# Edge keys brought to every partition by broadcast DMAs, in a four-layer graph network

## The diff under test

The keys are written once, by one DMA of 24 KB, from the staging tile to a list in DRAM. Four DMAs, each of 1536 keys, read the list back with every partition receiving the whole chunk (768 KB written each); all are issued by GpSimd, the first after the clearing of table 0, the second after that of table 1, the third after that of table 2, the fourth once eight groups have been scattered. `keys` with its 48 transposes is gone; `find_same` reads the keys from SBUF. `fill_rows` handles two steps (eight groups) at once and runs after every second step; the sums of two steps lie side by side in a bank of PSUM.

```diff
--- before.py
+++ after.py
@@ -47,6 +47,8 @@
     STRIPS_0 = N * N // P * CELL // BLANK
     GU = BANK // P
     U_DUPS = G // GU
+    CHUNK = 3
+    U_PAIR = 2
     assert G * GROUP_BITS + LOWEST < 254 and E % P == 0 and N == NT * P and D == 64 and KT == 8
 
     with ExitStack() as ctx:
...
@@ -126,6 +128,15 @@
             + [prob_own[:, :], cells_own[:, 0:NT * N]]
         side = cells_own[:, NT * N:(NT + 1) * N]
         heads_out = [tmp[:, (2 * NT + j) * N:(2 * NT + j + 1) * N] for j in range(2)]
+
+        key_list = nc.dram_tensor("key_list", [E], F32, kind="Internal")
+        key_rows = [tmp[:, 0:CHUNK * BANK], tmp[:, CHUNK * BANK:2 * CHUNK * BANK], cells_own[:, 0:CHUNK * BANK],
+                    tmp[:, 0:CHUNK * BANK]]
+        assert U_DUPS == CHUNK * len(key_rows) and U_DUPS % U_PAIR == 0
+
+        def sums_of(u, units):
+            c = u % U_PAIR * 4 * GU
+            return ps[:, 6 + u // U_PAIR % 2, c:c + 4 * GU * units]
 
         code = [wedge[:, 2, P + j * G:P + (j + 1) * G] for j in range(2)]
         blank = d_act[:, 0:(N * N + P) // P * CELL]
...
@@ -432,7 +444,14 @@
             eng.wait_ge(ids_step, 2)
             eng.tensor_tensor(stage[:, 4 * P:5 * P], stage[:, 4 * P:5 * P], stage[:, P:2 * P],
                               ALU.add).then_inc(ids_flat, 1)
+            eng.wait_ge(ids_flat, 1)
+            eng.dma_start(key_list[:].rearrange("(g p) -> g p", p=P), stage[:, 4 * P:5 * P]).then_inc(keys_out, 16)
             eng.wait_ge(blank_up, 1)
+
+            def fan_keys(c):
+                keys = slice(c * CHUNK * BANK, (c + 1) * CHUNK * BANK)
+                eng.dma_start(key_rows[c], key_list[keys].partition_broadcast(P)).then_inc(keys_in[c], 16)
+
             def clear(c):
                 table = cells[c][:, :].rearrange("(p r) a -> p (r a)", p=P)
                 for j in range(STRIPS_0):
@@ -441,6 +460,9 @@
 
             eng.wait_ge(landed[1], 16 * QUADS)
             clear(0)
+            eng.wait_ge(keys_out, 16)
+            eng.wait_ge(t_up, KT)
+            fan_keys(0)
 
             steps = [0]
 
@@ -475,12 +497,17 @@
             eng.tensor_copy(shares[:, :, 3], w_left[:, :]).then_inc(codes_up, 1)
             eng.wait_ge(codes_up, 1)
             eng.wait_ge(landed[3], 16 * QUADS)
-            for c in range(1, CHAINS):
-                clear(c)
+            clear(1)
+            fan_keys(1)
+            clear(2)
+            fan_keys(2)
 
             for g in range(G):
                 c, turn = g % CHAINS, g // CHAINS
-                eng.wait_ge(rows_up, g // GU + 1)
+                eng.wait_ge(rows_up, g // (U_PAIR * GU) + 1)
+                if g == U_PAIR * GU:
+                    eng.wait_ge(keys_read, CHUNK * GU)
+                    fan_keys(3)
                 if turn:
                     eng.wait_ge(added[c], 16 * turn)
                 else:
@@ -961,22 +988,26 @@
             def find_same(u):
                 if u == 0:
                     eng.wait_ge(small_read, 2)
-                eng.wait_ge(keys_up, u + 1)
+                if u % CHUNK == 0:
+                    eng.wait_ge(keys_in[u // CHUNK], 16)
+                if u >= 2:
+                    eng.wait_ge(shares_up, u - 1)
                 for j in range(GU):
                     g = GU * u + j
-                    eng.scalar_tensor_tensor(same_key[:, u % 2, j, :], ps[:, 6 + u % 2, j * P:(j + 1) * P],
+                    m = u % CHUNK * BANK + j * P
+                    eng.scalar_tensor_tensor(same_key[:, u % 2, j, :], key_rows[u // CHUNK][:, m:m + P],
                                              idx[:, 4, g:g + 1], onward[:, :], ALU.is_equal, ALU.mult,
                                              accum_out=alike[:, g:g + 1]).then_inc(keys_read, 1)
 
             def fill_rows(u):
-                g4 = slice(GU * u, GU * (u + 1))
-                eng.wait_ge(keys_read, GU * (u + 1))
+                g4 = slice(GU * u, GU * (u + U_PAIR))
+                eng.wait_ge(keys_read, GU * (u + U_PAIR))
                 link(eng.tensor_scalar(last_of[:, :], alike[:, g4], 1.0, None, ALU.is_equal))
                 link(eng.scalar_tensor_tensor(moved[:, :], idx[:, 4, g4], outside[:, 0:1], last_of[:, :], ALU.subtract,
                                               ALU.mult))
                 eng.tensor_scalar(place[:, g4], moved[:, :], outside[:, 0:1], None, ALU.add)
-                eng.wait_ge(shares_up, u + 1)
-                sums = ps[:, 6 + u % 2, 0:4 * GU].rearrange("p (g a) -> p g a", a=4)
+                eng.wait_ge(shares_up, u + U_PAIR)
+                sums = sums_of(u, U_PAIR).rearrange("p (g a) -> p g a", a=4)
                 eng.tensor_copy(rows[:, g4, 1], sums[:, :, 0])
                 eng.tensor_reduce(rows[:, g4, 2], sums[:, :, 1:4], mybir.AxisListType.X, ALU.add).then_inc(rows_up, 1)
 
@@ -1068,8 +1099,8 @@
                         flip(u + 3, (u + 3) % SLOTS, 16 * QUADS * ((u + 3) // SLOTS + 1))
                         lo_of_unit(u + 2, (u + 2) % SLOTS)
                         turned_out(L, u, o, o % SLOTS)
-                        if 2 <= u < U_DUPS + 2:
-                            fill_rows(u - 2)
+                        if 3 <= u < U_DUPS + 2 and u % U_PAIR:
+                            fill_rows(u - 3)
                         if 1 <= u <= U_DUPS:
                             find_same(u - 1)
                 elif L == 4:
@@ -1350,24 +1381,14 @@
             small()
             turn(0, range(3, KT), 0)
 
-            def keys(u):
-
-
-                if u >= 2:
-                    eng.wait_ge(rows_up, u - 1)
-                for j in range(GU):
-                    g = GU * u + j
-                    tr = eng.transpose(ps[:, 6 + u % 2, j * P:(j + 1) * P],
-                                       idx[:, 4, g:g + 1].to_broadcast([P, P]), ident[:, :])
-                tr.then_inc(keys_up, 1)
-
-
             def shares_of(u):
                 if u == 0:
                     eng.wait_ge(codes_up, 1)
+                if u >= 2 * U_PAIR and u % U_PAIR == 0:
+                    eng.wait_ge(rows_up, u // U_PAIR - 1)
                 eng.wait_ge(keys_read, GU * (u + 1))
                 for j in range(GU):
-                    mm = eng.matmul(ps[:, 6 + u % 2, 4 * j:4 * j + 4], same_key[:, u % 2, j, :],
+                    mm = eng.matmul(sums_of(u, 1)[:, 4 * j:4 * j + 4], same_key[:, u % 2, j, :],
                                     shares[:, GU * u + j, :], start=True, stop=True)
                 mm.then_inc(shares_up, 1)
 
@@ -1504,8 +1525,6 @@
                         turned_unit(L, u, u % SLOTS, u >= 2, u == 0)
                         if 2 <= u < U_DUPS + 2:
                             shares_of(u - 2)
-                        if 1 <= u <= U_DUPS:
-                            keys(u - 1)
                 elif L == 4:
                     for o in range(KT):
                         turned_unit(L, L * KT + o, o % SLOTS)
```

More of the change, by code:

```diff
@@ L93, in gnn_stack @@
         alike = sb("alike", [P, G])
-        last_of = sb("last_of", [P, GU])
-        moved = sb("moved", [P, GU])
+        last_of = sb("last_of", [P, U_PAIR * GU])
+        moved = sb("moved", [P, U_PAIR * GU])
         w_left = sb("w_left", [P, G])
@@ L242, in gnn_stack @@
         small_read = sem("small_read")
-        keys_up = sem("keys_up")
+        keys_out = sem("keys_out")
+        keys_in = [sem(f"keys_in{c}") for c in range(U_DUPS // CHUNK)]
         keys_read = sem("keys_read")
```

## The computation

```python
# N = 384 nodes, E = 6144 edges
mask = jnp.full((N, N), -jnp.inf, dtype=dtype)
mask = mask.at[src, dst].set(w[edge_type - 1])          # layer 0: the last edge of a cell counts
out = jax.ops.segment_sum(msg, dst, num_segments=n)     # layers 1, 2: sums over edges
W = jnp.zeros((OUTDIM, INDIM)).at[row, col].add(weight) # layer 3: sums over edges
```

## Baseline

| | value |
|---|---|
| time, median of 3 runs | 607.37 us (607.26 to 607.83) |
| profiled execution's own time | 607.16 us |
| its span | 605.3 us |
| PE busy | 582.6 us (96%) |
| DVE busy | 407.0 us (67%) |
| ACT busy | 271.5 us (45%) |
| POOL busy | 220.1 us (36%) |
| chain that ended last: PE | 82% |
| chain that ended last: DVE | 8% |
| granted clock of TensorE | 0.998 |

### One profiled run, no edit

One profiled execution on the slowest core, in us unless ns is written; L12 is line 12 of the kernel. 1 busy time (PEld: TensorE's weight loads), 2 busy tenths in 40 slices (PEclk: granted clock), 3 DMA queues, 4 the chain that ended last, 5 costly groups with the idle time before them and its releaser, 6 DMA issues.

```text
span 605.3 us, 9476 instructions
## 1 busy us (share of the span) xinstructions
PE 582.6 (96%) x3486; PEld 540.9 (89%) x3486; DVE 407.0 (67%) x758; ACT 271.5 (45%) x452; POOL 220.1 (36%) x253
## 2 busy tenths in 40 slices
PE   2999999999999999999999999999989999999996
PEld 1999999999999997778999999888779999888885
DVE  5999996776778668998878643433795333525455
ACT  4533325333354449998245555322364333424211
POOL 5958888875869934666001000000020000000013
PEclk9999999999999999999999999999999999999999
DMA  9997656679985792002546454534153334553002
GB/s 233 293 331 139 123 117 127 126 156 245 251 180 152 128 164 47 2 2 36 110 115 123 107 161 130 168 113 139 36 104 93 114 111 136 163 179 110 2 23 82
DMA packets 109228, 78.24 MB, mean 129 GB/s; under 512 B 46713, under 2 KB 101860, under 8 KB 109184
## 3 DMA queue, kind: packets, MB, share of 16 engines
q1 hardware_dynamic: 95872, 62.21, 38.7%
q0 software_dynamic: 13104, 15.42, 14.3%
q10 hardware_dynamic: 208, 0.03, 0.0%
HBM read 70.68 MB, written 6.96 MB: 128 GB/s over the span
## 4 chain that ended last, share of the span: by engine, by line
PE 82%; DVE 8%; ACT 5%; issue 2%; DMA 1%; SPq 0%; DVEq 0%; ACTq 0%
PE ps L1321 25%; PE ps L1322 25%; PE ps L1323 25%; ACT b_hi L720 2%; DVE b_lo L1025 2%; PE ps L1570 1%; PE ps L1585 1%; DMA x_sb<-in_x_dram 1%; DVE stats L895 1%; PE ps L1360 1%; PE ps L1640 1%; DVE x_sb L1201 1%; DVE ring_lo L891 1%; ACT tmp L713 1%; DVE b_lo L1192 1%
## 5 line engine op out<-in xcount | busy, mean ns | idle before, releaser
L1321 PE MATMUL ps<-a_hi,ring_hi 128*128 128x384 f32 (+1 forms) x352 | 118.6, 337 | 0.6 <-DVE a_lo L938 0.5
L1323 PE MATMUL ps<-a_lo,ring_hi 128*128 128x384 f32 (+1 forms) x352 | 117.8, 335 | 0.0
L1322 PE MATMUL ps<-a_hi,ring_lo 128*128 128x384 f32 (+1 forms) x352 | 117.7, 335 | 0.0
L889 DVE TENSOR_TENSOR ring_lo<-raw,ring_hi 128x1024 fp32r<-128x1024 f32 (+2 forms) x56 | 67.3, 1219 | 54.6 <-ACT ring_hi L595 54.5
L595 ACT ACTIVATE ring_hi<-raw 128x1024 fp32r<-128x1024 f32 (+2 forms) x56 | 57.5, 1047 | 57.7 <-PE ps L1323 57.7
L488 POOL DMA_INDIRECT cells<-rows,place x48 | 74.4, 1550 | 22.2 <-issue 11.8
L891 DVE TENSOR_TENSOR ring_lo<-ps,ring_hi 128x1024 fp32r<-128x1024 f32 x56 | 67.3, 1204 | 4.5 <-ACT ring_hi L600 4.4
L882 DVE STREAM_TRANSPOSE ps<-raw 128x1024 f32<-128x1024 f32 x56 | 70.0, 1251 | 0.5 <-DMA raw<-in_L_gnn_wq_dram 0.2
L1321 PEld LDWEIGHTS ps<-a_hi,ring_hi 128*128 128x128 f32 (+1 forms) x352 | 65.9, 187 | 1.2 <-issue 0.7
L1322 PE MATMUL ps<-ring_hi,d_act 128*128 128x512 f32 (+2 forms) x172 | 66.2, 385 | 0.0
L1322 PEld LDWEIGHTS ps<-a_hi,ring_lo 128*128 128x128 f32 (+1 forms) x352 | 65.9, 187 | 0.1
(11 more groups left out here) (253 smaller groups left out, 1281.1 us busy)
## 6 DMA issues: line engine op xcount, KB each, us to landing
raw<-in_L_gnn_W_dram SPq DMA_DIRECT2D x22, 512.0 KB, 3.7
raw<-in_L_gnn_W_self_dram SPq DMA_DIRECT2D x16, 512.0 KB, 4.4
raw<-in_L_gnn_W_neigh_dram SPq DMA_DIRECT2D x16, 512.0 KB, 4.2
cells<-d_act POOLq DMA_DIRECT2D x24, 192.0 KB, 6.6
raw<-in_L_gnn_wq_dram SPq DMA_DIRECT2D x32, 128.0 KB, 5.5
raw<-in_L_gnn_wiq_dram SPq DMA_DIRECT2D x32, 128.0 KB, 6.2
raw<-in_L_gnn_wk_dram SPq DMA_DIRECT2D x32, 128.0 KB, 2.7
raw<-in_L_gnn_wik_dram SPq DMA_DIRECT2D x32, 128.0 KB, 3.0
```

The costliest lines, as they stand in the source:

```text
L889: eng.tensor_tensor(d, r, as32(h), ALU.subtract).then_inc(w_lo, 1)
L1321: eng.matmul(out_, l[0], r[0], start=first, stop=False)
L1322: eng.matmul(out_, l[1], r[0], start=False, stop=False)
L1323: return eng.matmul(out_, l[0], r[1], start=False, stop=last)
```

## A guess before measuring

TensorE was taken to set the pace beside the first 14 units of weights, at 4.75 us each. From 607.4 us, less 5.9 for transposes, plus 1.8 of stall, it predicted 603.3 us, range 601.0 to 607.4 us.

## On the chip

The edit cost 0.76% of the run time.

The changed kernel takes 611.82 us (median of 6 runs, 610.27 to 613.83) against 607.59 us for the kernel before (6 runs, 607.26 to 608.23). The ratio is 1.0076, with a 95% interval of 1.0060 to 1.0092: it is slower. The profiled execution took 610.27 us, with a span of 608.4 us.

What follows compares the result with a forecast made beforehand.

Steps and rivals of the forecast that it cites:

- what the transposes cost: Beside the first 14 units of weights, removing 12 steps of four key transposes at 0.49 us takes 5.9 us off TensorE's chain.
- VectorE just keeps up: With fills of two steps at once, VectorE needs about 4.2 us to a unit, against 4.26 us for TensorE.
- the price of the broadcasts: Four 768 KB broadcasts behind GpSimd's clears: the first two land some 4 us late, stalling TensorE 1.5 to 2 us.
- how much VectorE can hide: VectorE works two units ahead and hides about 3.5 us of the late landing of the first two broadcasts.
- the late scatters stay hidden: Scatters end some 10 us later, but GpSimd waits 4.89 us before the mask and attention starts near 220 us.
- The way to the other side: Broadcasts 10 us late, TensorE waiting some 6 us, mask another 2 us: about 609.5 us; slower by over 0.2%: chance 0.12.

## Afterwards

### Why the prediction was wrong

The prediction said 603.3 us, faster, from three terms: 5.9 us won by taking 48 transposes off TensorE, VectorE just keeping up, and 1.8 us lost to late keys. The kernel took 611.82 us against 607.59.

**The main cause.** Broadcasts of 768 KB each, three of the four issued by 34.5 us, crowd the weights out of the DMA engines, and VectorE, which turns the weights, stands still until they land. From 25 to 50 us the weights' queue moved 2.35 MB where it had moved 3.81 MB, and GpSimd's queue 5.90 MB where it had moved 3.57. A load of weights took 20.7 us to land, where 12.4 us had been the longest. With the broadcasts left in, but VectorE comparing a resident matrix and waiting for no keys, the kernel took 611.19 us; with the broadcasts taken out as well, 601.94 us; adding them to the kernel before, where nobody reads them, gave 613.85 us against 607.23.

**Right in kind, too large in size: what the transposes cost.** 5.9 us were predicted, 0.49 us to a unit. With the transposes gone and no broadcast the kernel was 5.3 us faster than before (601.94 against 607.23 us, ratio 0.9897 to 0.9952), so TensorE did set the pace and the gain did reach the end. In the traces the units from 0 to 15 are 4.7 us shorter (62.61 against 67.31 us): the next matmul of the weights starts 0.39 us after a group of four transposes does, and 12 x 0.39 = 4.7 us. That is the size of the term, in place of 5.9. The rest lies ahead of the first unit, where the profiled kernels without transposes differ among themselves by 1.5 us, so it isn't shown to come from the change.

**Nearly right: VectorE just keeps up.** 4.2 us to a unit were predicted for VectorE, from halving the fills, and 4.26 us for TensorE. The first fill of eight groups did take no longer than one of four (0.75 us against 0.81). The units from 5 to 12 took 4.37 us each, 4.78 before, with VectorE busy for 9.93 of 10 us and TensorE for all of them: both were full. With fills of four groups they took 4.65 us. So neither engine could make good what had been lost.

**Wrong: the price of the broadcasts.** This is the step that failed. It asked only when the keys land, and put 1.5 to 2 us on it. The keys did land late, and VectorE waited 2.6 us for the first of them; but with the wait for keys taken out and the broadcasts left in, the kernel still took 611.19 us. The price lies in the loads of weights, which the sum had taken as unaffected although the DMA engines were already full. From 611.82 us with the broadcasts to 601.94 us without, it is 9.9 us in place of 1.8. The profiled executions of the two, both at a granted clock of 1.0, are 8.6 us apart in span (608.4 and 599.8 us), so most of it is not the clock.

**Wrong: how much VectorE can hide.** 3.5 us were assumed, from weights prepared two units ahead. VectorE's three stops add up to 8.9 us, and from unit 0 to unit 15 the changed kernel takes 9.0 us more than the one without broadcasts (71.61 against 62.61 us), so nothing was hidden. The trace shows TensorE's waits for VectorE at the matmuls of the shares, which need a comparison that VectorE makes late in its round. Doing those matmuls one unit later gave 609.72 us, and TensorE then waited nearly as long for the weights' low parts and the outputs' low parts: three stops within 20 us are more than that order hides either.

**Right: the late scatters stay hidden.** The first scatter starts 8.1 us later, yet GpSimd still waits 1.5 us for VectorE before it builds the mask, where it waited 4.9.

The way to the other side that the prediction named had the right path, TensorE without weights behind a blocked VectorE, but a wrong reason for it, keys 10 us late, and it was given too small a chance.

### What to carry to other kernels

Before work is moved from an engine to a DMA, read the DMA share of the stretch it lands in, and ask what else is in flight there. Where the DMA engines are full, as here, a new transfer is paid by the others, and the one with the nearest deadline shows it, on another queue and under another name. Price both: when the new data land, and how much later everything else lands. Here 3 MB were moved to save 4.7 us of TensorE, and three quarters of them went into the one stretch where the clears (27 of 192 KB) and the weights already filled the engines. And before a stop of a feeding engine is called hidden, ask whether that engine is full: one that is busy for 9.9 of 10 us has nothing to hide it with.

### What the runs showed of the hardware

- Two queues on the same DMA engines did not share them by need. From 25 to 50 us the packets of GpSimd's queue grew from 2.1 KB in the mean (3.57 MB in 1685) to 3.4 KB (5.90 MB in 1722), while those of the weights' queue stayed at 0.91 KB (3.81 MB in 4191, then 2.35 MB in 2574). GpSimd's queue sent as many packets as before, and the weights' queue 39% fewer. The Trainium skill, "DMA: Bandwidth & Descriptors", section "Queues, rings and completion order", says that each DMA engine goes round between its queues packet by packet. If that is so, larger packets in one queue leave less for the other; the trace agrees in direction, but does not show the rule, as the two queues' packets aren't equal in number and the profile's packets need not be the page's. Whether broadcasts cut into small packets would leave the weights more was not tried.
- Idle time of TensorE can cost more than itself, but need not. The changed kernel's six executions lie between 610.27 and 613.83 us; the fastest had a mean granted clock of 1.0, the others 0.994 to 0.999. With the broadcasts added to the kernel before, after a stretch of 4 us in which TensorE was busy for 1.58 us, the granted clock of the next one was 0.58, which mixes the level of 1.2 GHz with that of 2.4; with the transfers from places of their own it was 0.63 after 1.62 us. In the profiled execution of the changed kernel TensorE was busy for 1.22 us from 39 to 43 us, and the next 4 us were still granted 1.00. What decides between the two isn't shown.
- A comparison of 128 x 128 took VectorE as long with the keys in SBUF as with the keys in PSUM (0.34 to 0.35 us each).
